# Row sums of the first half on VectorE, and a new order of side work, in a two-layer graph kernel

## The diff under test

For the first half of batch 0, VectorE reduces the two chunks of `adj` in natural order, which it also transposes, over their 128 columns; the two results are added, and TensorE collects the four groups of 32 partitions with four products of 4 columns against a picking matrix. `sum_rows`, `turn_sums` and ScalarE's copy go. The loads of chunks 2 and 3 wait for the reductions and are issued after others. The start-up lists of GpSimd, ScalarE and VectorE are reordered. In the loop, side steps h 2 and h 3 come earlier, with own tables for the first and the last batch; two h0 steps stand ahead of the exponential in ScalarE's list and behind the product with `adj` in VectorE's; one row sum moves from t = 10 to t = 9; `output` of the half before stands behind the side step.

```diff
...
 SIDE = {(6, 1): ("y", 1, 0), (6, 3): ("y", 1, 1), (8, 1): ("h", 1, 0), (8, 3): ("h", 1, 1),
         (9, 3): ("v", 1, 0), (10, 3): ("v", 1, 1), (11, 2): ("z", 1, 0), (12, 1): ("z", 1, 1),
         (12, 3): ("v", 1, 2), (13, 2): ("v", 1, 3), (14, 1): ("y", 1, 2), (14, 3): ("y", 1, 3),
-        (0, 2): ("h", 0, 2), (1, 1): ("h", 0, 3), (1, 3): ("z", 0, 2), (2, 2): ("z", 0, 3),
+        (0, 1): ("h", 0, 2), (0, 3): ("h", 0, 3), (1, 3): ("z", 0, 2), (2, 2): ("z", 0, 3),
         (3, 1): ("v", 0, 4), (4, 1): ("v", 0, 5), (4, 3): ("v", 0, 6), (5, 2): ("v", 0, 7)}
-SUMS = {1: [(1, 1)], 3: [(1, 2)], 4: [(1, 3)], 6: [(1, 4), (1, 5)], 8: [(1, 6)], 10: [(1, 7)], 14: [(2, 0)]}
-H0 = {9: (2, 0), 10: (2, 1), 11: (2, 2), 12: (2, 3), 14: (2, 4), 0: (1, 5), 2: (1, 6), 3: (1, 7)}
+FIRST = {(0, 1): None, (0, 3): None, (1, 1): ("h", 0, 2), (1, 3): ("h", 0, 3), (2, 2): ("z", 0, 2),
+         (3, 1): ("z", 0, 3), (3, 3): ("v", 0, 4)}
+LAST = {(1, 3): None, (2, 2): ("z", 0, 2), (3, 1): ("z", 0, 3), (3, 3): ("v", 0, 4)}
+SUMS = {1: [(1, 1)], 3: [(1, 2)], 4: [(1, 3)], 6: [(1, 4), (1, 5)], 8: [(1, 6)], 9: [(1, 7)], 14: [(2, 0)]}
+H0 = {11: (2, 2), 12: (2, 3), 14: (2, 4), 0: (1, 5), 2: (1, 6), 3: (1, 7)}
+H0_AHEAD = {10: (2, 0), 11: (2, 1)}
 XB = {11: (2, 0), 13: (2, 1), 1: (1, 2), 5: (1, 3)}
 X1B = {8: (1, 0), 9: (1, 1), 0: (0, 2), 2: (0, 3)}
 STATS = {3: (0, 2), 4: (2, 4), 8: (4, 6), 10: (6, 8)}
...
             return (2 * a + r // QT) % HALVES * QT + r % QT
         def side_at(b, t, pos):
-            if (t, pos) not in SIDE:
+            own = FIRST if b == 0 else LAST if b == B - 1 else {}
+            place = own[(t, pos)] if (t, pos) in own else SIDE.get((t, pos))
+            if place is None:
                 return None
-            kind, later, n = SIDE[(t, pos)]
+            kind, later, n = place
             return (kind, b + later, n) if b + later < B else None
         def weight_buf(b, t):
...
                 a, c, h = chunk // 4, chunk // 2 % 2, chunk % 2
                 if chunk > 1:
                     sp.wait_ge(a_t_ready, 4 * (chunk - 1))
+                if chunk in (2, 3):
+                    sp.wait_ge(part_ready, chunk - 1)
                 for g in (0, 2, 1, 3):
                     sp.dma_start(rows[R * g:R * g + R, h], adj_v[a, c, h, g]).then_inc(rows_in[h], 16)
...
                 s = x_tile(a, QT * c)
                 if 2 * a + c >= HALVES:
                     sp.wait_ge(stored, (2 * a + c - HALVES + 1) * LOAD)
+                elif a == 1:
+                    sp.wait_ge(bn0, QT * (c + 1))
                 elif a == 2:
                     sp.wait_ge(setup_pe, 1)
                     sp.wait_ge(w_ready, 1)
...
                 sp.dma_start(bqk[:, 1], bk.rearrange("(t p) -> p t", p=P)).then_inc(biases_in, 16)
             for dst, src in ((w_f, w0), (wq_f, wq), (wk_f, wk), (wv_f, wv)):
                 sp.dma_start(dst, src.rearrange("(t p) d -> p t d", p=P)).then_inc(weights_in, 16)
-            load_rows(2)
-            load_rows(3)
             load_nat(0, 4)
             load_nat(0, 5)
             load_x(1, 0)
+            load_rows(2)
+            load_rows(3)
             load_rows(4)
             load_x(1, 1)
             load_nat(0, 6)
...
             for n in range(9, 12):
                 adj_lo(n)
             rstd_x1(0, 0)
+            rstd_x1(0, 1)
             adj_lo(12)
-            rstd_x1(0, 1)
             adj_lo(13)
+            adj_lo(14)
             rstd_x(1, 0)
-            adj_lo(14)
+            adj_lo(15)
+            rstd_x(1, 1)
             add_b0(0, 2)
-            adj_lo(15)
             add_b0(0, 3)
-            rstd_x(1, 1)
+            adj_lo(16)
             add_bv(0, 0)
+            adj_lo(17)
             add_bv(0, 1)
-            adj_lo(16)
             add_b0(1, 0)
-            adj_lo(17)
             rstd_x1(0, 2)
+            adj_lo(18)
             rstd_x1(0, 3)
-            adj_lo(18)
-            add_b0(1, 1)
             adj_lo(19)
             for b in range(B):
...
                         adj_lo(n)
                     if t in (6, 14) and b + 1 < B:
                         rstd_x1(b + 1, 0 if t == 6 else 2)
+                    if b == 0 and t == 0:
+                        add_b0(1, 1)
                     if t in XB and b + XB[t][0] < B:
                         add_b0(b + XB[t][0], XB[t][1])
                     if t in X1B and b + X1B[t][0] < B:
...
             for n in range(KT):
                 h0_relu(0, n)
                 adj_hi(n)
-            adj_hi(8)
-            adj_hi(9)
             g_split(0, 0)
-            act.wait_ge(sums_done, 1)
-            act.activation(sums[:, :], bank_s[:, :], ACT.Copy).then_inc(sums_ready, 1)
-            adj_hi(10)
-            adj_hi(11)
+            for n in range(8, 12):
+                adj_hi(n)
             row_sums(0, 4)
             row_sums(0, 5)
+            adj_hi(12)
             h1_relu(0, 0)
-            adj_hi(12)
             adj_hi(13)
             h1_relu(0, 1)
             adj_hi(14)
...
             h0_relu(1, 0)
             side_hi(("z", 0, 0))
             side_hi(("z", 0, 1))
+            adj_hi(16)
             h0_relu(1, 1)
-            adj_hi(16)
             g_split(0, 1)
-            for r in range(QT):
-                side_hi(("v", 0, r))
+            side_hi(("v", 0, 0))
+            side_hi(("v", 0, 1))
             adj_hi(17)
+            side_hi(("v", 0, 2))
+            side_hi(("v", 0, 3))
             h0_relu(1, 2)
             h0_relu(1, 3)
+            h0_relu(1, 4)
+            adj_hi(18)
             h1_relu(0, 2)
-            h1_relu(0, 3)
-            adj_hi(18)
-            h0_relu(1, 4)
-            row_sums(1, 0)
             adj_hi(19)
             for b in range(B):
                 for t in range(TILES):
                     side_hi(side_at(b, t - 1, 3))
+                    if t in H0_AHEAD and b + H0_AHEAD[t][0] < B:
+                        h0_relu(b + H0_AHEAD[t][0], H0_AHEAD[t][1])
                     act.wait_ge(s_done, nth(TILES, b, t))
                     if t < KT:
                         act.wait_ge(gk_ready, nth(KT, b, t))
                     act.activation(score_bank(b, t), score_bank(b, t), ACT.Exp,
                                    bias=gk[:, t % KT:t % KT + 1]).then_inc(exp_ready, 1)
+                    if b == 0 and t == 0:
+                        h1_relu(0, 3)
                     if t in (7, 15) and b + 1 < B:
                         h1_relu(b + 1, 0 if t == 7 else 2)
                     side_hi(side_at(b, t, 1))
...
                     if n < TILES * B:
                         adj_hi(n)
                     side_hi(side_at(b, t, 2))
+                    if b == 0 and t == 0:
+                        row_sums(1, 0)
                     for later, k in SUMS.get(t, []):
                         if b + later < B:
                             row_sums(b + later, k)
...
                     dve.wait_ge(rsum_ready, nth(KT, a, QT * c + QT - 1 - QT))
                     dve.reciprocal(rinv0[:, :], rsum[:, QT * c:QT * c + QT]).then_inc(rinv0_ready, 1)
                 else:
-                    dve.wait_ge(sums_turned, 1)
+                    dve.wait_ge(sums_done, 1)
                     dve.reciprocal(rinv0[:, :], bank_t[:, 0:QT]).then_inc(rinv0_ready, 1)
             def layer0_end(a, n):
...
                     dve.tensor_copy(s0[:, :], att[:, 0, C + CH:C + CH + 1]).then_inc(weights_ready, 1)
                     dve.wait_ge(weights_ready, 1)
-            dve.memset(ones[:, :], 1.0)
-            dve.memset(ones_r[:, :].bitcast(F32), 1.0).then_inc(ones_ready, 1)
+            def add_rows(h):
+                dve.wait_ge(rows_in[h], LOAD)
+                dve.tensor_reduce(part[:, h], rows[:, h], AXIS, ALU.add).then_inc(part_ready, 1)
+            dve.memset(ones[:, :], 1.0).then_inc(ones_ready, 1)
+            dve.memset(pick[:, :], 0.0).then_inc(pick_zero, 1)
             dve.memset(v_hi[:, :, C:VW].bitcast(F32), 1.0)
             dve.memset(wv_hi[:, :, C + 1:VW].bitcast(F32), 0.0)
             dve.memset(wv_lo[:, :, C + 1:VW].bitcast(F32), 0.0)
+            dve.wait_ge(pick_zero, 1)
+            dve.wait_ge(ident_ready, 1)
+            dve.tensor_reduce(pick[:, 3 * R:4 * R], ident[:, :].rearrange("p (g r) -> p r g", g=G), AXIS,
+                              ALU.add).then_inc(pick_ready, 1)
             stats_x(0, 0, 4)
             transpose_tile(0)
             transpose_tile(1)
...
             for r in range(2, 7):
                 transpose_tile(r + 1)
                 h0_split(0, r)
+            add_rows(0)
             h0_split(0, 7)
             split_w()
-            transpose_tile(8)
-            transpose_tile(9)
+            add_rows(1)
+            dve.wait_ge(part_ready, 2)
+            dve.tensor_tensor(parts[:, :], part[:, 0], part[:, 1], ALU.add).then_inc(parts_ready, 1)
             g_rest(0, 0)
-            transpose_tile(10)
-            transpose_tile(11)
+            for n in range(8, 12):
```

(68 more changed lines are left out.)

## The computation

```python
h = jnp.maximum(_layernorm(x), 0.0)                        # layer 0
x = x + (adj @ (h @ W + b)) / adj.sum(axis=-1, keepdims=True)
h = jnp.maximum(_layernorm(x), 0.0)                        # layer 1
query, keyt, value = h @ Wq.T + bq, h @ Wk.T + bk, h @ Wv.T + bv
weight = adj * jnp.exp(query @ keyt.T)
weight = weight / jnp.sum(weight, axis=2, keepdims=True)
x = x + weight @ value
```

## The kernel as it stood

| | |
|---|---|
| median of 3 runs | 746.45 us (745.06 to 747.78) |
| the profiled execution: time, span | 747.71 us, 745.9 us |
| TensorE (PE) busy | 709.6 us, 95% |
| VectorE (DVE), ScalarE (ACT), GpSimd (POOL) busy | 455.2, 474.4, 462.6 us |
| mean granted TensorE clock | 0.991 |
| chain that ended last | PE 78%, DVE 10%, ACT 6%, issue 4%, DMA 1% |
| VectorE idle ahead of the first half's last h0 split, and ahead of g_lo | 1.27 us, 3.96 us |

### One profiled run, no edit

How to read it: one execution, slowest core, us unless ns; L and a number is a source line. 1 busy time by engine, 2 the same in 40 slices (tenths; PEclk the granted TensorE clock), 3 DMA queues, 4 the chain that set the end, 5 groups by cost and what they waited for, 6 DMA issues and landing times.

```text
span 745.9 us, 12418 instructions
## 1 busy us (share of the span) xinstructions
PE 709.6 (95%) x4216; PEld 626.7 (84%) x4216; DVE 455.2 (61%) x1125; ACT 474.4 (64%) x858; POOL 462.6 (62%) x423
## 2 busy tenths in 40 slices
PE   2987999999999999999999999999999999999997
PEld 2876898888989888898988989888888989888797
DVE  5577567665676657675676657667567654735332
ACT  5546776667666677666676766757666577745342
POOL 4756766575666657657675666756667565654343
PEclk9989999999999999999999999999999999999999
DMA  9963666354552575515663347534554245200111
GB/s 250 216 146 80 142 142 170 84 113 116 145 137 57 127 166 135 134 33 142 142 170 86 84 108 160 142 74 113 151 147 120 59 115 117 81 5 1 28 29 29
DMA packets 99582, 83.92 MB, mean 113 GB/s; under 512 B 8640, under 2 KB 91840, under 8 KB 99520
## 3 DMA queue, kind: packets, MB, share of 16 engines
q1 hardware_dynamic: 96512, 81.30, 44.8%
q10 hardware_dynamic: 3008, 1.84, 0.9%
HBM read 74.71 MB, written 8.39 MB: 111 GB/s over the span
## 4 chain that ended last, share of the span: by engine, by line
PE 78%; DVE 10%; ACT 6%; issue 4%; DMA 1%; POOL 0%; ACTq 0%; DVEq 0%
PE att L795 7%; PE att L793 7%; PE att L794 7%; PE bank_s L793 6%; PE bank_s L795 6%; PE bank_s L794 6%; PE agg L793 6%; PE agg L794 6%; PE agg L795 6%; PE bank_t L793 6%; PE bank_t L795 5%; PE bank_t L794 5%; DVE a_t L594 2%; DVE pf L772 2%; ACT bank_s L537 1%
## 5 line engine op out<-in xcount | busy, mean ns | idle before, releaser
L412 POOL TENSOR_TENSOR lo<-pf,hi 128x512 fp32r<-128x512 f32 x128 | 165.6, 1294 | 204.8 <-ACT hi L546 204.8
L349 POOL TENSOR_TENSOR lo<-a_t,hi 128x512 fp32r<-128x512 f32 x128 | 165.7, 1295 | 17.2 <-ACT hi L450 16.0
L772 DVE TENSOR_TENSOR pf<-bank_s,a_t 128x512 f32<-128x512 f32 x118 | 81.4, 690 | 105.4 <-ACT bank_s L537 105.1
L793 PE MATMUL att<-v_hi,hi 128*128 128x258 f32 x512 | 144.9, 283 | 0.0
L795 PE MATMUL att<-v_hi,lo 128*128 128x258 f32 x512 | 144.6, 282 | 0.0
L794 PE MATMUL att<-v_lo,hi 128*128 128x256 f32 x512 | 144.3, 282 | 0.0
L537 ACT ACTIVATE bank_s<-bank_s,gk 128x512 f32<-128x512 f32 x118 | 77.9, 660 | 96.8 <-PE bank_s L795 95.8
L546 ACT ACTIVATE hi<-pf 128x512 fp32r<-128x512 f32 x128 | 80.8, 631 | 71.5 <-DVE pf L772 70.8
L793 PE MATMUL agg<-hi,h_hi 128*128 128x512 f32 x256 | 103.9, 406 | 3.6 <-POOL lo L349 3.6
L450 ACT ACTIVATE hi<-a_t 128x512 fp32r<-128x512 f32 x128 | 80.8, 632 | 34.3 <-DVE a_t L594 13.2
L795 PE MATMUL agg<-hi,h_lo 128*128 128x512 f32 x256 | 102.3, 400 | 0.0
(11 more groups left out here) (152 smaller groups left out, 1425.8 us busy)
## 6 DMA issues: line engine op xcount, KB each, us to landing
rows<-in_adj_dram SPq DMA_DIRECT2D x124, 256.0 KB, 4.7
nat<-in_adj_dram SPq DMA_DIRECT2D x240, 128.0 KB, 2.7
xs<-in_x_dram SPq DMA_DIRECT2D x60, 128.0 KB, 4.7
out_dram<-xs SPq DMA_DIRECT2D x60, 128.0 KB, 2.3
rows<-in_adj_dram ACTq DMA_DIRECT2D x4, 256.0 KB, 8.7
xs<-in_x_dram ACTq DMA_DIRECT2D x4, 128.0 KB, 5.0
xs<-in_L_gnn_W_dram SPq DMA_DIRECT2D x1, 256.0 KB, 6.4
xs<-in_L_gnn_Wq_w_dram SPq DMA_DIRECT2D x1, 256.0 KB, 6.0
```

The source lines that it names most:

```text
L349: pool.tensor_tensor(lo[:, adj_buf(n)], a_t[:, n % RING], hi[:, adj_buf(n)], ALU.subtract).then_inc(a_lo_ready, 1)
L412: pool.tensor_tensor(lo[:, w], pf[:, t % 2], hi[:, w], ALU.subtract).then_inc(p_lo_ready, 1)
L772: dve.tensor_tensor(pf[:, t % 2], score_bank(b, t), a_t[:, (TILES * b + t) % RING], ALU.mult).then_inc(p_ready, 1)
L793: pe.matmul(dst, l_hi, r_hi, start=start, stop=False)
```

## Forecast, written ahead of the run

The prediction took TensorE to bound the kernel, busy 709.6 of 745.9 us. Its terms, 3.5 (row sums) + 5 (start-up waits) + 8 (loop waits) + 1.5 (clock) = 18 us, gave 728.5 us, range 722 to 738.

## Measured

The edit saved 2.7% of the run time.

The kernel after takes 727.43 us (median of four executions), against 746.63 us for the kernel before in the same comparison: the ratio is 0.973, with a 95% interval of 0.969 to 0.977. The medians lie 19.2 us apart, and the ratio stands for 20 us. In the two profiled executions the spans are 745.9 and 724.5 us, 21.4 us apart.

A forecast was written before the change was run, and what follows sets the result against it.

The forecast's parts named there:

- the loop's term: In the loop, earlier h sides and moved h0 and row-sum work save 8 of 11.4 us of TensorE's waits.
- the sums' term: First half of batch 0: row-sum products of 4.5 us leave TensorE; 3.5 us counted as gain.
- 1.5 us of low clock in the last batch: Behind the longest wait for ht_lo the clock stood at 0.83; closing that wait gains 1.5 us.
- The discount of about 3 us on the waits: In the loop, TensorE waits 7.3 us for ht_lo and 4.1 for v_lo; only 8 of 11.4 us counted.
- The pace: First-half tiles: ScalarE's two activations and one copy set 1.6 us a tile against 1.4 us left on TensorE.
- The start-up's order: Start-up: copies awaited at aggregate products (3.6 us) and transposes (2.0 us) go first; about 5 us net of 8.
- the slow stretches go with the idle time: Start-up: slow stretches after the idle time, at clock 0.89, vanish with it; part of about 5 us net.
- Adding the two: Start-up: 3.5 us for the row sums and about 5 us for the new order entered as separate terms.
- The reductions on VectorE: Start-up: two reductions of 2.5 us each mostly hide where VectorE sat idle for 1.3 and 4.0 us.
- The other side: After the first half, late chunks 2 and 3 starve TensorE; moved ScalarE work delays exponentials: 752 us; slower 0.04.

## Looking back

### Why the prediction came out right, and where its terms were off

The forecast was 728.5 us and the kernel takes 727.43 us. The main cause of the gain is the order of side work in the loop, which closed two waits of TensorE that came back in nearly every batch. It gave 11.2 of the 21.4 us between the two profiled spans. With the h steps (transposes of the normalised input) alone put back in the six middle batches the kernel took 732.52 us, about 6 us more than with the whole change, and the trace had TensorE waiting again for ht_lo, the low part that VectorE makes of them, six times, 5.0 us. With the h0 steps (layer 0's normalised input) and one row sum alone put back it took 732.43 us, also about 6 us more, and the wait for v_lo, the low part of the values, was there again in the loop, six times, 4.3 us. Both low parts had been ready to be made, but stood behind work that TensorE did not await: ht_lo behind 1.7 us of output arithmetic, the product with `adj` and a transpose on VectorE, v_lo behind a row sum and an h0 step on ScalarE and VectorE.

The forecast's sum was 18 us. The two traces are 21.4 us apart and the medians 19.2 us, so that the forecast came within 1.1 us is in part luck: by the traces the loop's term was some 4 us too small and the sums' term up to 1 us too large.

- **The loop.** The forecast took 8 of the 11.4 us of the recurring waits, and 1.5 us of low clock in the last batch, 9.5 in all. The traces have 11.2 us from the loop and 2.6 from the last batch, 13.8. That term was undersized. The discount of about 3 us on the waits was not needed: in place of the 11.4 us none appeared in the loop and 1.0 us in the last batch. That the moved steps fell into idle time of VectorE and ScalarE, which were busy for 61% and 64% of the span, fits this and is seen for the values' high part on ScalarE; it was not tested by itself. Each closed wait also gave back a little more than its idle time: the 9.3 us of waits brought back by the two runs cost 5.2 and 6.1 us, 11.3 in all, between the same two instructions of the loop. The reason is not shown; the first product behind such a wait took 0.33 us to the next one's start instead of 0.23 us, which is a small part of it.
- **The row sums.** The forecast gave them 3.5 us, from 4.5 us of products less a pace that ScalarE would set at 1.6 us a tile. With TensorE's sums alone put back, the kernel took 729.78 us, 2 to 4 us more, which is not clear of noise, and its trace was 2.8 us behind at the end of the start-up. The pace was the wrong step: ScalarE's copies came every 1.5 us, but it had begun ahead, TensorE's trace has no wait between tiles, and the stage of the first eight tiles shrank by the full 4.5 us (from 17.5 to 13.0 us). What the forecast lacked is loss further on. With TensorE's sums put back and the same granted clock between 31 and 45 us (0.76), TensorE reached the ninth tile at 42.06 us against 37.95, so the lead was 4.1 us there; at the end of the start-up it was 2.8. Of the 1.3 us, about 1.0 are three waits that only the kernel with the reductions has (0.5 us for the normalised input, 0.3 for ht_lo, 0.2). Against the kernel before, the collecting products took 1.5 instead of 1.0 us and the y products (layer 0's weight product) behind them 5.3 instead of 4.4 us; that goes with the low clock of this execution and is no steady cost of the change, for in another execution with the same start-up they ran at the full clock and took 0.9 and 3.9 us, 0.7 of it a wait for the reciprocal.
- **The start-up's order.** The forecast gave it 5 us net of 8; the kernel after with TensorE's sums put back is 4.8 us ahead of the kernel before at the end of the start-up. Those are single traces, and four with the same start-up spread over 3.3 us there, so the agreement to 0.2 us is chance. That the slow stretches go with the idle time did not hold as said: the granted clock between 45 and 80 us was full, but between 31 and 45 us it was 0.76 against 0.88.
- **Adding the two was right for this change only.** The forecast treated the sums as a saving of their own. With the sums alone moved and the old order kept the kernel took 747.85 us against 746.98: nothing. The lead of TensorE went into an idle stretch of 3.2 us for g_lo, the low part of the first aggregate, which stood behind transposes of a chunk of `adj` whose buffer the reduction now frees late. With g put first it took 747.38 us against 747.15, and the lead went into 2.1 us for a reciprocal and a wait at the transposes grown from 2.0 to 4.0 us.
- **The reductions on VectorE.** They were estimated at 2.5 us each and said to hide in idle time; they took 2.27 and 2.28 us and, in the new order, delayed nothing that TensorE waited for.
- **The other side.** That chunks 2 and 3, held back by the reductions, would starve TensorE is what happened in the old order, where it ate the gain but cost nothing beyond it. In the new one the transposes of tiles 8 to 11 came at 31.4 us and TensorE reached them at 37.95.

### What to carry to other kernels

Two waits of 0.7 and 0.8 us that recur in nearly every batch were worth more here (11.2 us) than the whole start-up rewritten (7.6 us), and they are found by counting: the view of waits gives total, times and longest. To close one, look at the list of the engine that releases it, and move work that nobody awaits from ahead of the releasing step into the time when that engine idles. Work taken off the bounding engine in the start-up paid here only when the other lists put next what that engine needs next; otherwise the lead came back as idle time a few microseconds later, so judge such a saving with its reorder and not alone.

### What the runs showed of the hardware

The start-up spreads between executions by 3.3 us, more than the last batch's places or the row sums are worth. Four kernels have the same program up to t = 5 of batch 0: the kernel after, and those with the h places, the h0 places and the last batch's places put back. Their traces reach it at 97.12, 98.74, 95.42 and 98.17 us. The granted clock between 31 and 45 us was 0.76, 0.88, 1.00 and 0.88, and between 60 and 80 us 1.00, 0.91, 1.00 and 0.91. At the start of the launch nine products ran at the lower level in the trace of the kernel after (13.84 to 17.77 us) and six in the one with the h0 places put back (13.06 to 15.76 us), whose program is the same there. The Trainium skill, TensorE: Matmul & The Clock Gate, section What's actually happening, says that the number of slow products at a kernel's start varies from run to run; the two traces agree, and the four add that later falls of the clock vary as well. So a part worth 2 to 3 us is read from the stretch of the trace that it changes: the last batch's places cost 2.4 us there, and the 2.5 us between the medians would not have shown it alone.

In the start-up VectorE's subtraction with two inputs in SBUF took 0.87 to 1.00 us for 256 columns while GpSimd subtracted beside it, and 0.37 to 0.41 us ahead of that, when GpSimd was idle as it began or at an operation of 4 columns. In the loop of the kernel before, one that began beside a GpSimd subtraction took 1.51 us. The reductions took the same 2.27 and 2.28 us, the first with GpSimd at work until 25.0 us, the second with GpSimd idle. The Trainium skill, SBUF — State Buffer, section Who interferes with whom, says that an operation of VectorE with two inputs in SBUF contends with GpSimd's reads and that `tensor_reduce` never does; the traces agree on both.
